# The slot products moved behind the quad products, in four column tiles and another PSUM bank

**Profile.** The page is one execution under the profiler, slowest core; times in us unless marked ns, Lnnn a source line. Parts: engine busy times, 40 slices in busy tenths (PEclk is TensorE's granted clock), DMA queues, the critical chain, the costliest instruction groups (busy, mean ns, idle before and its releaser), DMA issues.

```text
span 294.5 us, 6342 instructions
## 1 busy us (share of the span) xinstructions
PE 241.9 (82%) x2577; PEld 152.0 (52%) x2577; DVE 167.6 (57%) x495; ACT 102.8 (35%) x255; POOL 62.7 (21%) x78
## 2 busy tenths in 40 slices
PE   1967889999999999998989959688774773789990
PEld 1945566687877878556245434344331331344450
DVE  6786969789897975863345644355440440535302
ACT  1014565757668585723223350020200200200211
POOL 4748785866404000000100000000000000000000
PEclk9999799999999999998699995899996897999997
DMA  4579287674970000099599999999999999999916
GB/s 82 163 174 340 41 297 207 244 253 139 342 300 3 3 1 2 2 382 414 174 350 381 424 423 408 421 419 411 417 422 413 417 420 411 416 422 398 383 39 214
DMA packets 22077, 82.26 MB, mean 279 GB/s; under 512 B 2560, under 2 KB 8416, under 8 KB 17952
## 3 DMA queue, kind: packets, MB, share of 16 engines
q1 hardware_dynamic: 18192, 78.37, 68.0%
q0 software_dynamic: 2208, 2.56, 4.3%
q10 hardware_dynamic: 1648, 0.94, 1.2%
HBM read 80.09 MB, written 1.77 MB: 278 GB/s over the span
## 4 chain that ended last, share of the span: by engine, by line
PE 44%; DMA 33%; DVE 12%; ACT 5%; issue 3%; SPq 1%; DVEq 0%; ACTq 0%
PE psum L493 38%; DMA ring<-in_L_ffn_w_dram 32%; PE psum L272 5%; DVE late L883 2%; DVE ring L878 2%; ACT ring L1304 2%; DVE hidden L1180 1%; DMA ring<-in_mask_BS_i_dram 1%; ACT late L1421 1%; ACT ring L1291 1%; DVE late L910 1%; DVE late L1085 1%; DVE hidden L963 1%; DVE late L956 1%; DVE hidden L888 1%
## 5 line engine op out<-in xcount | busy, mean ns | idle before, releaser
L493 PE MATMUL psum<-late 32*128 32x192 f32 (+5 forms) x608 | 60.7, 326 | 15.1 <-DVE hidden L1180 10.2
L493 PE MATMUL psum<-ring 128*32 128x128 f32 (+5 forms) x908 | 62.1, 322 | 5.7 <-ACT ring L1304 2.4
L493 PEld LDWEIGHTS psum<-late 32*128 32x128 f32 (+3 forms) x608 | 44.1, 188 | 33.6 <-DVE hidden L1180 12.8
L493 PEld LDWEIGHTS psum<-ring 128*32 128x32 f32 (+3 forms) x908 | 42.6, 147 | 18.5 <-issue 6.7
L493 PE MATMUL psum<-ring,group_slots 128*32 128x384 f32 x384 | 38.7, 559 | 11.7 <-DMA ring<-in_L_ffn_w_dram 11.0
L493 PE MATMUL psum<-ring,late 128*32 128x384 f32 (+2 forms) x428 | 45.4, 500 | 1.5 <-ACT late L1427 1.4
L1180 DVE TENSOR_TENSOR hidden<-hidden,psum 128x384 f32<-128x384 f32 x60 | 29.2, 550 | 26.4 <-PE psum L493 26.1
L1199 DVE COPY late<-psum 128x384 f32<-128x384 f32 x8 | 7.9, 983 | 48.6 <-PE psum L493 48.6
L878 DVE SCALAR_TENSOR_TENSOR ring<-ring,late 128x512 f32<-128x512 f32 x48 | 31.7, 701 | 6.8 <-ACT ring L1304 5.7
L487 POOL COPY group_slots<-slots_t 64x192 f32<-64x192 f32 (+1 forms) x16 | 5.5, 346 | 134.0 <-PE psum L493 87.2
L493 PEld LDWEIGHTS psum<-ring,group_slots 128*32 128x32 f32 x384 | 14.3, 124 | 35.1 <-issue 33.5
(11 more groups left out here) (121 smaller groups left out, 224.2 us busy)
## 6 DMA issues: line engine op xcount, KB each, us to landing
ring<-in_L_ffn_w_dram SPq DMA_DIRECT2D x58, 1152.0 KB, 10.8
ring<-in_L_ffn_w_dram SPq DMA_DIRECT2D x8, 576.0 KB, 6.0
late<-in_L_ffn_w_dram SPq DMA_DIRECT2D x2, 1152.0 KB, 9.0
out_dram<-hidden SPq DMA_DIRECT2D x4, 384.0 KB, 3.8
late<-in_L_tok_tok_table_dram,late POOLq DMA_INDIRECT x16, 3.4
ring<-in_L_tok_type_table_dram SPq DMA_DIRECT2D x1, 192.0 KB, 3.1
pos_type_table<-ring SPq DMA_DIRECT2D x1, 192.0 KB, 1.9
ring<-in_L_attn_Wq_dram SPq DMA_DIRECT2D x2, 96.0 KB
```

The lines of the kernel that those rows point to most:

```text
L493: return pe.matmul(to, of, by, start=start, stop=stop, skip_group_check=True)
```

**Timings so far.**

| what | value |
|---|---|
| median of 3 runs | 297.69 us (294.92 to 298.63) |
| the profiled execution's own time | 296.2 us |
| its span in the profile | 294.5 us |
| TensorE (PE) matmul busy | 241.9 us (82%) |
| VectorE (DVE) busy | 167.6 us (57%) |
| ScalarE (ACT) busy | 102.8 us (35%) |
| chain that ended last | PE 44%, DMA 33%, DVE 12%, ACT 5% |
| iterations of the loop that hold slot products | about 52 to 116 us, 12.8 us each |

**Reference program.**

```python
h = h + attention(layernorm(h))
x = layernorm(h)
xn = x / max(norm(x, axis=2), EPS)             # per token
logits = einsum('bmd,dnp->bmnp', xn, phin)     # 64 experts, one slot each
d = softmax(logits, axis=1)                    # over the 128 tokens
xs = einsum('bmd,bmnp->bnpd', xn, d)           # the slots: input of the experts
y = experts(xs) combined with softmax(logits, axis=-1)
```

**Patch.** The slot products move from between mains and rests to between quads and pads. Each product with a 64-row column tile of PSUM becomes two with 32 rows, so there are 24 calls instead of 12, in four column tiles instead of two. For chunks 0 to 4 their results go to bank 3 instead of bank 6; the scores that next write bank 3 wait until ScalarE has copied the slots out, and the router's transposes no longer wait for that except in chunk 6. The router's rows get a second buffer, so VectorE writes the rows of chunk r when the slots of chunk r - 2, not r - 1, are done. ScalarE copies the slots after the values and the first two banks of q and k.

```diff
--- before.py
+++ after.py
@@ -114,8 +114,8 @@
         (emb, gam, bet, mask, ntab, ntop, ids_g, idx), end = carve(
             late, 0, [NB * J * D, D, D, S, 3 * B, 3 * B, 3 * B, 2 * B])
         assert end <= W1C, end
-        (w_o, w_o_rest, yn, yn_t, xn, xn_t, exp_d, disp, disp_t, phi_a, phi_pad, w_pad), end = carve(
-            late, W1C, [J * D, J * D, J * D, 3 * S, J * D, 3 * S, S, S, P, J * P, P, 2 * 2 * DB])
+        (w_o, w_o_rest, yn, yn_t, xn0, xn1, xn_t, exp_d, disp, disp_t, phi_a, phi_pad, w_pad), end = carve(
+            late, W1C, [J * D, J * D, J * D, 3 * S, J * D, J * D, 3 * S, S, S, P, J * P, P, 2 * 2 * DB])
         (stats, mv, var, rs, tmp, eps, log_v, small, par, den_y, rec_y, phi_w), end = carve(
             late, end, [36, 12, 8, 8, 8, 6, 8, 16, 2, J * H, J * H, 6])
         assert end <= LATE, end
@@ -129,7 +129,7 @@
         k_sb = k_sb.rearrange("p (k m) -> p k m", k=3)
         v_aug = v_aug.rearrange("p (n j h e) -> p n j h e", n=2, j=J, h=H)
         xa_t, yn_t, xn_t = (a.rearrange("p (k m) -> p k m", k=3) for a in (xa_t, yn_t, xn_t))
-        xa, xn, yn = (a.rearrange("p (j d) -> p j d", j=J) for a in (xa, xn, yn))
+        xa, xn0, xn1, yn = (a.rearrange("p (j d) -> p j d", j=J) for a in (xa, xn0, xn1, yn))
         w_pad = w_pad.rearrange("p (q j d) -> p q (j d)", q=2, j=J)
         pv_sb = pv_sb.rearrange("p (j q m) -> p j q m", j=J, q=3)
         emb = emb.rearrange("p (n j d) -> p n j d", n=NB, j=J)
@@ -275,7 +275,7 @@
         LAST = NC - 1
 
         def router_rows(c):
-            return yn if c == LAST else xn
+            return yn if c == LAST else (xn0, xn1)[c % 2]
 
         def router_rows_t(c):
             return yn_t if c == LAST else xn_t
@@ -290,7 +290,7 @@
             return psum[:, 3, 0:P] if c == LAST else psum[:, NBK, 3 * S:4 * S]
 
         def slot_bank(c):
-            return psum[:, 2 if c == LAST else MB, 0:KT1 * J * NPAIR].rearrange("p (k j n) -> p k n j", k=KT1, j=J)
+            return psum[:, 2 if c == LAST else MB if c > LAST - 3 else 3, 0:KT1 * J * NPAIR].rearrange("p (k j n) -> p k n j", k=KT1, j=J)
 
 
 
@@ -557,6 +557,9 @@
                 if n == 0:
                     pe.wait_ge(v_ready, c + 1)
                     pe.wait_ge(qk_ready, 6 * (c + 1))
+                    if c > 2:
+
+                        pe.wait_ge(slots_ready, 2 * (c - 2))
                 else:
                     pe.wait_ge(squared, 6 * c + 2 * n)
                 for g in range(4):
@@ -603,7 +606,7 @@
 
             def turn_xn(c):
                 pe.wait_ge(xn_ready, c + 1)
-                if 0 < c < LAST:
+                if c == LAST - 1:
                     pe.wait_ge(slots_ready, 2 * c)
                 turn_rows(router_rows(c), router_bank(c)).then_inc(xnt_full, 1)
 
@@ -626,8 +629,10 @@
                 pe.wait_ge(dispt_ready, c + 1)
                 for k in range(KT1):
                     for j in range(J):
-                        for e in range(2):
-                            ins = mm(slot_bank(c)[DB * e:DB * (e + 1), k, :, j], router_rows(c)[:, j, k:D:KT1],
+                        for i in range(4):
+                            e, h = i // 2, i % 2
+                            ins = mm(slot_bank(c)[32 * i:32 * (i + 1), k, :, j],
+                                     router_rows(c)[:, j, KT1 * 32 * h + k:KT1 * 32 * (h + 1):KT1],
                                      disp_t[:, NE * j + e:NE * (j + 1):2], True, True)
                 ins.then_inc(xs_full, 1)
 
@@ -688,11 +693,11 @@
                 if c > 1:
                     turn_dispatch(c - 2)
                 project_mains(c + 1)
-                if c > 1:
-                    slots(c - 2)
                 project_rests(c + 1)
                 weigh(c, 1)
                 project_quads(c + 1)
+                if c > 1:
+                    slots(c - 2)
                 project_pads(c + 1)
                 if c > 0:
                     turn_xn(c - 1)
@@ -979,8 +984,8 @@
                 ins.then_inc(xa_ready, 1)
 
             def centre_router(r):
-                if 0 < r < LAST:
-                    dve.wait_ge(xs_full, r)
+                if 1 < r < LAST:
+                    dve.wait_ge(xs_full, r - 1)
                 settle()
                 for j in range(J):
                     ins = centre(router_rows(r)[:, j, :], hidden[:, r * J + j, :], ROU, j, length[:, j:j + 1])
@@ -1369,10 +1374,10 @@
                 if c > 1:
                     copy_dispatch(c - 2)
                 chain_power(c)
+                copy_v(c + 1)
+                copy_qk(c + 1, (0, 1))
                 if c > 1:
                     copy_slots(c - 2)
-                copy_v(c + 1)
-                copy_qk(c + 1, (0, 1))
                 copy_qk(c + 1, (2,))
                 if c > 0:
                     copy_xnt(c - 1)
```

**Predicted.** The prediction took TensorE to bound the loop: 0.5 us lost in each of iterations 2 to 4, about 1.5 us, less some 0.3 us won in other slot products, makes 1.2 us slower: 298.8 us, between 295.6 and 301.6 us.

**Effect.** New time over old: 0.9891, so faster.

The changed kernel takes 294.09 us (median of 20 runs, 291.64 to 296.62) against 297.62 us before (20 runs, 294.92 to 299.08). The ratio is 0.9891, with a 95% interval of 0.9866 to 0.9916: 1.1% faster, about 3.3 us. The profiled execution took 294.04 us with a span of 292.3 us.

The account below looks back on a forecast made before the run.

Parts of the forecast that it names:

- That TensorE sets the pace there: In the loop, TensorE is busy 12.79 of 12.80 us in iteration 4, so only its own sequence counts.
- the second weighing must wait for the last two masks: In the loop, its first third runs from 87.5 us, the rest waits until about 88.15 us for VectorE.
- each of iterations 2 to 4 loses 0.5 us: Loop: quads and slot products end later; 0.5 us lost per iteration after giving back 0.3 us for a smoother handover.
- The sum: Whole kernel: about 1.5 us lost, less some 0.3 us won in the other slot products, makes 1.2 us slower.
- 1.1 us for the 48 narrow loads: Slot products: 26 ns per load makes 1.24 us; 0.7 to 1.25 us possible, 1.1 us taken, against 1.13 us now.
- a switch of 0.2 us: In the loop, added to slot products of 1.1 us after the quads, so that they end at 90.3 us.
- The 0.3 us that the sum counted as won at the other slot products: Other slot products: some 0.3 us won, subtracted from the loss of about 1.5 us.
- The prediction's own case for the other side: Slot products: narrow loads overlap in four column tiles and take 0.6 us; five iterations and the tail gain, giving 295.5 us.

**Why the prediction was wrong.**

The forecast was 298.8 us, 1.2 us slower; the kernel became about 3.3 us faster. The main cause of the outcome is the shape of the slot products: 24 products on four 32-row column tiles take 0.7 us where 12 on two 64-row tiles took 1.2 us. With that shape alone, all else as before, the kernel took 293.80 us against 297.77 us (ratio 0.9890), as much as the full change gives (0.9891); with the place, bank and buffers alone it took 297.96 us against 297.77 us, no difference that can be measured. Either half of the narrow products is worth as much as the other: with them in the loop alone (in the new place) the ratio was 0.9930, with them behind the loop alone (in the old place) 0.9929.

**What bounds the loop.** That TensorE sets the pace there was right only for iterations 5 and 6, where what the change took off its sequence came off the period (12.67 to 12.04 and 11.99 us). In iterations 2 to 4 it was as busy, but VectorE, at 11.0 of 12.8 us, was right behind it, and had waits of its own for TensorE and ScalarE (1.3 us in iteration 4 after the change). With narrow products these iterations kept their 12.8 us: in the new place TensorE waits for VectorE's masks (0.4 us idle), in the old place it waits 0.4 us for the router's rows, which VectorE also makes.

**What the masks cost.** The forecast said that without the slot products in between, the second weighing must wait for the last two masks, and that each of iterations 2 to 4 loses 0.5 us. The mechanism is there, and its size too if the products keep their length: with the new place and wide products these iterations grew from 12.8 to 13.3 us, and iteration 5 did not. In the full change the 0.5 us that the narrow products save just pays for it.

**The length of the products: the step that failed.** The sum took 1.1 us for the 48 narrow loads, a choice between 0.7 us and the 1.25 us that 26 ns per load of that shape would make. Measured is 0.72 us, 15 ns per load. The 26 ns belong to the weighings and quads, which have 128 moving columns where the slot products have 32; the prediction itself suspected that this sets their pace. Put right, that term turns 0.5 us lost in each of iterations 2 to 4 into nothing, and gives 0.5 us in each of iterations 5 and 6 and at the last slot products. A second, smaller term was off too: the sum had a switch of 0.2 us beside the products, and the trace shows no gap ahead of them and 0.04 us behind. Wide products in the new place have a gap of 0.20 us ahead of them; narrow ones have the tile shape of the quads. So iterations 5 and 6 gain 0.15 to 0.2 us more where narrow products and the new place come together. In all TensorE gains about 1.8 us (1.31 us in the loop, 0.5 us behind it) where 1.2 us were to be lost. The 0.3 us that the sum counted as won at the other slot products has no row behind it: with wide products in the new place iterations 5 and 6 gained under 0.05 us each. The prediction's own case for the other side (products of 0.6 us, 295.5 us) had the right length; only it let five iterations gain, and two did.

**What no step spoke of.** Those 1.8 us are about half of the gain, and would have made about 295.8 us. The forecast put TensorE's clock at nothing, and the rest is tied to it. In the trace before, the granted clock fell to 0.50 (1.2 GHz) at about 138 us, some 2.5 us ahead of the first group of experts, which then took 6.17 us where it takes 4.08 us at 2.4 GHz; DMA, which bounds most of what follows, waited for that group. From the start of the last slot products to the next transfer of weights in the chain that ended last it was 12.88 us before and 9.49 us after, 3.4 us less, of which the shorter products are 0.5 us. Other kernels point the same way. With narrow products only behind the loop, worth 0.5 us by TensorE's sequence, the kernel was 0.71% (2.1 us) faster and the group took 4.08 us. The new place with wide products, whose loop is 1.5 us longer, lost nothing measurable, in runs with a mean clock of 0.938 against 0.932. With nothing but useless products in four waits behind the loop the mean clock was 0.941 against 0.932 over all runs and the median 0.5% lower, but the difference in time is not clear of noise.

The amount fits roughly, as an estimate. A mean clock of 0.932 on a span of 295 us is 40 us at half clock, 0.940 is 35 us. Over the 49 runs of the kernel before, each microsecond more at half clock goes with 0.23 us more of time (a straight fit), so 5 us are worth about 1.1 us: with the 1.8 us that makes 2.9 us, inside the interval of 2.5 to 4.0 us. For narrow products behind the loop alone (0.943) the same reckoning gives 2.0 us, and 2.1 us were measured. The fit shows that clock and time go together over the runs; that the clock makes this share of the gain is argued from it, not measured by itself.

**What stays open** is why the clock holds. With narrow last products the first group had the full clock in all four traces, with wide ones it had not in three of four, the fall being shortest (5.24 us for the group) with useless products in the waits. But TensorE was not busier just ahead of it: from 136 to 138 us it was busy for 1.65 us before and for 1.24 us after. One trace of a kernel shows one execution, so how often the clock falls at this place in each kernel isn't known either.

**What to carry to other kernels.**

Take the cost of a small product from a row with its own moving size, not only its weight shape: loads with 32 weight columns took 26 ns with 128 moving columns and 15 ns with 32. Where a wait for another engine would follow, time taken off a busy engine is lost: here, with the shape alone, 0.5 us less of products bought nothing in the three iterations in which VectorE was as late, and 0.5 us or more in the two in which it had slack. Look for such iterations and count only those. And where a stage's end releases a saturated DMA queue, look at the granted clock of that stage before pricing its matmuls: here a fall of the clock cost one group 2.1 us in one trace, more than the 1.8 us that the change took off TensorE's sequence.

**What the runs showed of the hardware.**

- Halving a tile's columns from 64 to 32, and going to four tiles in turn instead of two, cut a weight load with its 32-column product from 47 ns to 15 ns, to less than a third; twice as many of them took 0.72 us instead of 1.13 us.
- Narrow slot products behind the quads, which have the same tile shape, followed without a gap in the weight loads; wide ones, with another shape, after 0.20 us. Behind slot products, with their 32 moving columns, the gap at a change of shape was only 0.04 us.
- With useless matrix products in waits of 0.35 to 0.57 us the mean granted clock was 0.941 over 12 runs, against 0.932 in 23 runs of the kernel before on the same chip; the median time was 0.5% lower, which is not clear of noise over all runs.
- The granted clock stood at 0.50 or 1.00 in all but 10 to 15 of the windows of 1 us of each trace, and those few lie where it changed. The Trainium skill ("TensorE: Matmul & The Clock Gate", Terms and The HAM clock gate) names these two levels, and the traces agree.
